# A hybrid convolution, attention and expert kernel: item 0's attentions ordered ahead of item 1's work, and a tail by batch item

## The diff under test

TensorE's program puts item 0's linear attention, its third-layer queries and its tanh scores ahead of item 1's window sums, residual, projections and tokens, and three groups of `stay_busy` calls there go; in the tail three more are shrunk. ScalarE makes the second tanh buffer wholly by itself. VectorE takes item 1's attended tokens ahead of the second list of largest sums, and applies their norm inside it. The weights of the non-local values move to another bank and to ScalarE. Behind the sorting, the sum of the product-key experts, the non-local scores, values, copies and products go by item, and the first two gate and up projections of the mixture are split into a product for each item. The diff is cut to its core; the new banks of transposes, key columns and weights (`T1_BANK`, `T2_BANK`, `WSIM_BANKS`, and `EXPERT_BANKS = (7, 5)`) are left out.

```diff
         NBUF = BUFFERS // NB
-        ACT_ADDS = [HB, HB // 2, HB // 4, 0]
+        ACT_ADDS = [HB, HB, HB // 4, 0]
         HALVES = [range(n * TPB, (n + 1) * TPB) for n in range(NB)]
...
             ln_pow(HALVES[1])
-            for b in range(0, 8):
+            for b in range(0, 6):
                 window_adds(b)
             ln_pow(HALVES[0])
-            for b in range(8, NBAT):
+            for b in range(6, NBAT):
                 window_adds(b)
             link(nc.gpsimd.tensor_tensor(spread_sum[:], ident[0:PARTS * E, 0:E], ident[0:PARTS * E, E:2 * E], ALU.add))
...
             chosen_less_largest(0)
+            ln_pow(HALVES[1])
             chosen_less_largest(1)
-            ln_pow(HALVES[1])
             probabilities(0)
             probabilities(1)
             pair_sums(2)
...
             weighted_images(5)
+            ticket = linear_attended(0)
             weighted_images(6)
+            norm_apply(ticket, t_b[:], HALVES[0])
             weighted_images(7)
-            ticket = linear_attended(0)
+            def similarity_weights(half):
+                dve.wait_ge(s["wsim_psum"], half + 1)
+                nc.vector.tensor_copy(wsim[:, half, :], bank(WSIM_BANKS[half])).then_inc(s["prep_ready"], 1)
+            similarity_weights(0)
             weighted_images(8)
-            norm_apply(ticket, t_b[:], HALVES[0])
             weighted_images(9)
             dve.wait_ge(s["qrep_ready"], 1)
             dve.wait_ge(s["kcol_ready"], 1)
-            query_key_sums(1)
+            query_key_sums(2)
             dve.wait_ge(s["wsum_used"], NBAT * TPB)
             nc.vector.tensor_copy(dcnT[:, batchcols(1)].rearrange("q (h a w) -> q a h w", a=2, w=WW),
                                   bank(7)[:, 0:TOK].rearrange("q (a h w) -> q a h w", a=2, w=WW)).then_inc(s["dcn_ready"], 1)
             with dve.If(far_v > 0):
                 far_all_shifts(1, 0)
-            query_key_sums(2)
+            query_key_sums(3)
             residual(1)
-            dve.wait_ge(s["htan_ready"], 2)
-            query_key_sums(3)
-            for half in range(2):
-                dve.wait_ge(s["wsim_psum"], half + 1)
-                nc.vector.tensor_copy(wsim[:, half, :], bank((3, 7)[half])).then_inc(s["prep_ready"], 1)
-            dve.wait_ge(s["gc_psum"], 1)
-            nc.vector.tensor_copy(gcomb[:], bank(3)[:, 0:C])
-            nc.vector.tensor_copy(cbrow[:], bank(3)[0:1, C:2 * C]).then_inc(s["prep_ready"], 1)
+            similarity_weights(1)
             ticket = attended(0)
             norm_apply(ticket, t_a[:], HALVES[0])
             dve.wait_ge(s["ln_T"], norm_tiles(2, 0) + TPB)
-            nc.vector.tensor_copy(xlT[:, 0:TOK], bank(KV_BANK[0])[:, 0:TOK]).then_inc(s["xlT0_ready"], 1)
+            nc.vector.tensor_copy(xlT[:, 0:TOK], bank(T2_BANK[0])[:, 0:TOK]).then_inc(s["xlT0_ready"], 1)
             linear_ticket = linear_attended(1)
             def lists(t, after_first=None):
...
             largest_sums(0)
             strike(0)
-            largest_sums(1)
             ticket = attended(1)
+            largest_sums(1, lambda: norm_apply(ticket, t_a[:], HALVES[1]))
             strike(1)
-            norm_apply(ticket, t_a[:], HALVES[1])
             inverse_sum(0)
             inverse_sum(1)
             lists(2)
...
             hidden(3)
-            dve.wait_ge(s["peer_psum"], TILES)
-            link(nc.vector.tensor_tensor(t_b[:], tiles4(bank(EXPERT_BANK)), t_a[:], ALU.add))
-            layer_norm(t_b[:], 1e-5)
-            dve.wait_ge(s["ln_tile"], norm_tiles(3, 1) + TPB)
-            nc.vector.tensor_tensor(t_b[:], t_b[:], xl[:, :, 0:C], ALU.add)
+            def after_experts(n):
+                some = slice(n * TPB, (n + 1) * TPB)
+                dve.wait_ge(s["peer_psum"], (n + 1) * TPB)
+                link(nc.vector.tensor_tensor(t_b[:, some], bank(EXPERT_BANKS[n])[:, 0:TOK].rearrange("q (t c) -> q t c", c=C),
+                                             t_a[:, some], ALU.add))
+                return norm_stats(t_b[:], 1e-5, HALVES[n])
+            tickets = [after_experts(n) for n in range(NB)]
+            for n in range(NB):
+                norm_apply(tickets[n], t_b[:], HALVES[n])
             for n in range(NB):
                 dve.wait_ge(s["ln_T"], norm_tiles(3, n) + TPB)
                 last = nc.vector.bn_stats(bst[:, n, :], bank((4, 3)[n])[:, batchcols(n)])
...
+            def values_copied(n):
+                some = slice(n * TPB, (n + 1) * TPB)
+                dve.wait_ge(s["gw_psum"], n + 1)
+                nc.vector.tensor_copy(gw[:, some], bank((2, 1)[n])[:, 0:TOK].rearrange("q (t c) -> q t c", c=C)).then_inc(s["gw_ready"], 1)
+            def nonlocal_attended(n):
+                some = slice(n * TPB, (n + 1) * TPB)
+                dve.wait_ge(s["prob_ready"], (n + 1) * TPB)
+                link(nc.vector.reciprocal(rsum[:, some], rsum[:, some]))
+                dve.wait_ge(s["t5_ready"], 1)
                 dve.wait_ge(s["nl_psum"], n + 1)
                 for t in HALVES[n]:
                     last = nc.vector.scalar_tensor_tensor(t_a[:, t, :], bank(NL_BANKS[n])[:, tokcols(t)], rsum[:, t:t + 1], t_b[:, t, :],
                                                           ALU.mult, ALU.add)
                     last.then_inc(s["t6_ready"], 1)
                 dve.wait_ge(s["t6_ready"], (n + 1) * TPB)
-                tickets.append(norm_stats(t_a[:], 1e-5, HALVES[n]))
-            for n in range(NB):
-                norm_apply(tickets[n], t_a[:], HALVES[n])
+                return norm_stats(t_a[:], 1e-5, HALVES[n])
+            largest_scores(0)
+            values_copied(0)
+            largest_scores(1)
+            values_copied(1)
+            first = nonlocal_attended(0)
+            second = nonlocal_attended(1)
+            norm_apply(first, t_a[:], HALVES[0])
+            norm_apply(second, t_a[:], HALVES[1])
             dve.wait_ge(s["router_psum"], 1)
             rl = bank(2)[:, 0:TILES * E].rearrange("q (t e) -> q t e", e=E)
             link(nc.vector.tensor_reduce(rden[:], rl, AX.X, ALU.max))
...
                 if adds < HB:
-                    act.wait_ge(s["hsum_ready"], b)
-                    last = nc.scalar.activation(htan[:, b % 2, adds:], hsum[:, b % 2, adds:], ACT.Tanh)
+                    act.wait_ge(s["hsum_ready"], b - 1)
+                    last = nc.scalar.activation(htan[:, b % 2, adds:], hsum[:, 1 - b % 2, adds:], ACT.Tanh)
                 last.then_inc(s["htan_ready"], 1)
             def scores_exp(n):
...
                 .then_inc(s["dcn_ready"], 1)
-            window_copy(3)
             key_logs(0)
             query_logs(0)
+            window_copy(3)
             act.wait_ge(s["zeros_ready"], 3)
             key_values(0)
             tokens_copied(0)
...
             scores_exp(1)
+            act.wait_ge(s["gc_psum"], 1)
+            nc.scalar.activation(gcomb[:], bank(6)[:, 0:C], ACT.Copy)
+            nc.scalar.activation(cbrow[:], bank(6)[0:1, C:2 * C], ACT.Copy).then_inc(s["value_weights_ready"], 1)
             exp_all(1)
             exp_chosen(0)
             exp_unchosen(0)
...
                                      bias=wt("first", "theta_b")[0:CI, :]).then_inc(s["thT_ready"], 1)
-            for t in range(TILES):
-                act.wait_ge(s["nmax_ready"], 2 * (t // 2) + 2)
-                nc.scalar.activation(prob[:, t, :], bank(3 if t < 2 else 5)[:, (t % 2) * TOK:(t % 2 + 1) * TOK], ACT.Exp,
+            def score_exp(t):
+                act.wait_ge(s["nmax_ready"], t // TPB * TPB + TPB)
+                nc.scalar.activation(prob[:, t, :], bank((3, 5)[t // TPB])[:, (t % 2) * TOK:(t % 2 + 1) * TOK], ACT.Exp,
                                      bias=nmax[:, t:t + 1], accum_out=rsum[:, t:t + 1]).then_inc(s["prob_ready"], 1)
-            act.wait_ge(s["probT_psum"], TILES)
-            nc.scalar.activation(probT[:, 0], bank(6).rearrange("q (a w) -> q a w", w=TOK), ACT.Copy)\
-                .then_inc(s["probT_first"], 1)
+            def prob_copied(n):
+                act.wait_ge(s["probT_psum"], (n + 1) * 2 * TPB)
+                nc.scalar.activation(probT[:, n], bank(6 + n).rearrange("q (a w) -> q a w", w=TOK), ACT.Copy)\
+                    .then_inc(s["probT_ready"], 1)
+            score_exp(0)
+            score_exp(1)
+            score_exp(2)
+            prob_copied(0)
+            score_exp(3)
+            prob_copied(1)
             for n in range(NB):
                 act.wait_ge(s["ln_T"], norm_tiles(4, n) + TPB)
...
             pe.wait_ge(s["winw_ready"], 3)
-            window_sums(3, range(0, 2))
             residual_product(0)
-            window_sums(3, range(2, K2))
             projections(0)
+            window_sums(3, range(0, 4))
+            key_sums(0)
+            window_sums(3, range(4, K2))
             pe.wait_ge(s["winw_ready"], TILES)
             tokens(0)
-            key_sums(0)
+            numerators(0)
             images_again(7)
```

(165 more changed lines are left out.)

31 lines of the change are left out of this document (12 added, 19 removed).

## What the kernel has to compute

```
x = x + deformable_conv(_gn(x))
# linear attention, with softplus of queries and keys
KV = einsum('bmn,bcn->bmc', K, V); norm = 1 / einsum('bnm,bm->bn', Q, K.sum(-1) + EPS)
x = x + gamma[0] * einsum('bnm,bmc,bn->bcn', Q, KV, norm)
t = _to_tokens(x)
# additive attention of _ln_t(t)
h = tanh(q[:, :, None, :] + k[:, None, :, :] + bt)
e = exp(einsum('bijq,qo->bij', h, Wa) + ba[0])
t = t + einsum('bij,bjd->bid', e / (sum(e) + EPS), x)
# experts by product keys, of _ln_t(t): top 16 of 64 keys twice, then the top 16 of their sums
sx, ix = top_k(sim[0], 16); sy, iy = top_k(sim[1], 16)
scores, pk_idx = top_k(sx[..., :, None] + sy[..., None, :], 16)
t = t + einsum('bnhk,bnhkd->bnd', softmax(scores) * gelu(x . w_down), w_up)
# non-local attention of _ln_t(t); the batch norm runs over all tokens of both items
feat = relu(gamma * (x - mean) * rsqrt(var + EPS) + beta)
attn = softmax(einsum('bqd,bkd->bqk', feat @ theta, feat @ phi))
t = t + x + (attn @ (feat @ g)) @ w + w_b        # x is _ln_t(t)
# mixture of experts of _ln_t(t): router over 16 experts, top 6, with a capacity; 2 shared experts
p = softmax(x @ router + bias); top 6 of p, gates by place in the expert's queue
t = t + shared(x) + sum(gate * (silu(x @ w_gate) * (x @ w_up)) @ w_down)
```

## Baseline

| what | value |
|---|---|
| time, median of 3 | 206.45 us (206.18 to 206.8) |
| the profiled execution | 206.14 us, span 204.4 us |
| TensorE busy | 161.1 us, 79% |
| VectorE busy | 145.5 us, 71% |
| ScalarE busy | 80.9 us, 40% |
| GpSimd busy | 59.4 us, 29% |
| mean granted TensorE clock | 0.883 |
| chain of waits by engine | PE 45%, DVE 36%, ACT 6%, POOL 5%, issue 4% |

### One profiled run, no edit

The page is one execution under the profiler, slowest core; times in us unless marked ns, Lnnn a source line. Parts: engine busy times, 40 slices in busy tenths (PEclk is TensorE's granted clock), DMA queues, the critical chain, the costliest instruction groups (busy, mean ns, idle before and its releaser), DMA issues.

```text
span 204.4 us, 2918 instructions
## 1 busy us (share of the span) xinstructions
PE 161.1 (79%) x882; PEld 98.3 (48%) x889; DVE 145.5 (71%) x721; ACT 80.9 (40%) x173; POOL 59.4 (29%) x104
## 2 busy tenths in 40 slices
PE   7889789999997989772875499201698899999993
PEld 2367559998694745431323145200544676433430
DVE  1653898991679880599999939999877465855551
ACT  4463556100631995628992128102000532522110
POOL 8691100372345800110550443534503002000000
PEclk9988969999999999998599559955556999999999
DMA  6930000000000000000000000000000000000001
GB/s 190 391 165 0 3 0 2 0 3 0 0 5 3 0 3 0 0 2 0 3 2 0 0 2 0 0 2 0 0 3 2 0 0 0 3 0 2 0 0 51
DMA packets 1283, 4.27 MB, mean 21 GB/s; under 512 B 113, under 2 KB 881, under 8 KB 1010
## 3 DMA queue, kind: packets, MB, share of 16 engines
q1 hardware_dynamic: 1120, 3.90, 5.1%
q10 hardware_dynamic: 146, 0.17, 0.3%
HBM read 3.81 MB, written 0.26 MB: 20 GB/s over the span
## 4 chain that ended last, share of the span: by engine, by line
PE 45%; DVE 36%; ACT 6%; POOL 5%; issue 4%; DMA 2%; POOLq 0%; DVEq 0%; ACTq 0%
PE ps L1202 40%; DVE simr L783 6%; DVE conv_sb L787 4%; DVE conv_sb L778 4%; DVE candr L800 3%; PE ps L1301 3%; DVE arena L812 3%; POOL gn_sh L335 2%; ACT arena L1080 2%; DVE xl L479 2%; DVE bst L468 2%; DVE arena L803 2%; DVE arena L797 2%; DMA x_sb<-x 2%; POOL rstd L358 1%
## 5 line engine op out<-in xcount | busy, mean ns | idle before, releaser
L1202 PE MATMUL ps<-idle_work 128*128 128x512 bf16 (+1 forms) x78 | 25.4, 452 | 8.7 <-DVE veps L473 5.7
L1202 PE MATMUL ps<-arena,w_first 128*32 128x256 f32 (+1 forms) x200 | 19.7, 377 | 6.1 <-ACT arena L1080 5.2
L364 POOL TENSOR_TENSOR wprod<-wprod 128x256 f32<-128x256 f32 x20 | 14.1, 727 | 27.5 <-DVE wprod L655 27.5
L358 POOL TENSOR_TENSOR rstd<-veps,neg_half 128x2 f32<-128x2 f32 x10 | 7.1, 710 | 44.2 <-DVE veps L473 44.2
L1202 PEld LDWEIGHTS ps<-idle_work 128*128 128x128 bf16 x85 | 8.9, 116 | 20.8 <-issue 9.8
L1080 ACT ACTIVATE arena<-qrep,kcol 128x256 f32<-128x256 f32 x46 | 18.8, 495 | 0.2
L1202 PE MATMUL ps<-xlT,w_moe 128*128 128x512 f32 x36 | 18.7, 620 | 0.0
L1202 PEld LDWEIGHTS ps<-arena,w_first 128*32 128x32 f32 (+1 forms) x200 | 13.3, 144 | 11.1 <-ACT arena L1080 6.5
L655 DVE TENSOR_TENSOR wprod<-ps,win_w 128x640 f32<-128x640 f32 x20 | 15.5, 816 | 3.3 <-ACT win_w L1011 1.8
L1202 PE MATMUL ps<-w_first,wprod 128*128 128x128 f32 x100 | 12.7, 276 | 0.0
L393 POOL TENSOR_TENSOR arena<-conv_sb 128x64 f32<-128x64 f32 (+5 forms) x28 | 7.2, 295 | 18.6 <-DVE conv_sb L787 18.6
(11 more groups left out here) (251 smaller groups left out, 342.3 us busy)
## 6 DMA issues: line engine op xcount, KB each, us to landing
w_moe<-pack_moe SPq DMA_DIRECT2D x1, 1728.0 KB, 10.5
w_peer<-pack_peer SPq DMA_DIRECT2D x1, 1057.5 KB, 6.8
w_conv<-pack_conv SPq DMA_DIRECT2D x1, 280.0 KB, 3.8
x_sb<-x SPq DMA_DIRECT2D x1, 256.0 KB, 3.5
out<-out_sb SPq DMA_DIRECT2D x1, 256.0 KB, 2.2
w_mid<-pack_mid SPq DMA_DIRECT2D x1, 232.0 KB, 4.8
w_first<-pack_first ACTq DMA_DIRECT2D x1, 167.0 KB, 3.3
rows<-row ACTq DMA_DIRECT2D x1, 2.8 KB
```

Source lines behind the costliest of these rows:

```text
L358: nc.gpsimd.tensor_tensor(rstd[:, tiles], veps[:, tiles], neg_half[:, tiles], ALU.pow).then_inc(s["ln_rstd"], 1)
L364: nc.gpsimd.tensor_tensor(w[:, 0:2], w[:, 0:2], w[:, 2:4], ALU.add).then_inc(s["wsum_ready"], 1)
L1202: return nc.tensor.matmul(out, lhsT, rhs, start=start, stop=stop)
```

## Measured

Run time went up by 0.99%.

The changed kernel takes 1.0099 times as long as the kernel before, with a 95% interval of 1.0057 to 1.0141: 208.95 us median against 206.32 us in the same comparison. Its profiled execution took 208.56 us (span 206.8 us), that of the kernel before 206.14 us (span 204.4 us). The executions of the changed kernel lie at 207.44, 208.56 and 209.35 us with mean granted clocks of 0.907, 0.891 and 0.875.

A forecast was written before the change was run, and what follows sets the result against it. Bounds: tanh chain before 89 us, VectorE's sorting to 151 us, then TensorE and small steps between engines. Terms -0.5 - 0.7 + 1.5 + 1.4 = +1.7 us, taken in part: 207.5 us, range 204.7 to 209.5.

The forecast's parts named there:

- non-local part: Tail: two bias products (0.46 each) and item 1's transposes behind item 0's products end item 1's attention about 1.5 us later.
- two terms of the front: Before the tail: 1.5 us gained at item 0's attention exponential, of which 0.5 us stays at 122 us.
- First stretch: Before 89 us: item 0's score products issue at once, ending ScalarE's 2.02 us idling; tanhs end no earlier; gain 1.5 us.
- The half microsecond: Before 89 us: this much gain goes to the weight product and copy now put before item 0's attended tokens.
- The late window copy: Before 89 us: tile 3's window copy, which released VectorE at 52.54, comes about 2.5 us later.
- Middle: 89 to 151 us: ScalarE's copy of normalised item 1 waits behind a GpSimd-released exponential; about 1 us lost, 0.5 gain left.
- Ahead of the batch norm: Tail's start: halving the expert sum and moving the residual sum away save about 0.7 us net.
- Router and mask: Tail: halved projections ahead of item 1's transposes and the router delay it another 1.4 us; early work ends in mask wait.

## Review

### Why the prediction was right, and which of its terms were off

The prediction was 207.5 us, slower, range 204.7 to 209.5; 208.95 us was measured (ratio 1.0099, 1.0057 to 1.0141). The direction and the causes hold. The size does not quite: a rise of 1.05 us was forecast, and the medians rose by 2.63 and the traced spans by 2.42. The term of the non-local part was too small, the sum was discounted without need, and two terms of the front came near their numbers partly by luck.

**The main cause.** The tail by item makes the kernel slower. With the tail changed alone the kernel took 1.0153 times the time before (1.0115 to 1.0192). Two parts of it carry this. The first gate and up projections in halves stood ahead of item 1's transposes and ahead of the router; put back whole behind the router they let the router's mask come 1.54 us sooner (8.11 us behind item 1's attended tokens instead of 9.65, and 8.12 before the change). The non-local attention by item put item 1's transposes, copy and product behind item 0's product: 11.66 us from the first theta product to item 1's tokens instead of 9.42, and 11.41 where the theta products ran at full clock. With both put back the ratio fell to 1.0023 (0.9991 to 1.0056), and in its trace the two intervals are as before once the time at half clock is taken off.

**First stretch: 1.5 us of gain forecast, 1.3 measured at item 0's exponential.** The step said that item 0's exponential had waited for products that stood behind item 1's projections, and that the tanhs themselves would end no earlier. They ended 0.72 us later, at 77.41 us against 76.69, which left 1.30 of the 2.02 us of wait as gain: the exponential came at 78.72 against 80.02. The half microsecond taken off for the weight product and copy ahead of item 0's attended tokens was hardly paid: these came 2.00 us behind the exponential (80.72), before 1.93 (81.95). These tokens were 1.23 us earlier than before, so two errors of opposite sign, 0.7 and 0.4 us, nearly cancelled. The late window copy was 3.2 us later than before, not 2.5.

**Middle: 0.5 us of the gain left, 0.59 measured.** VectorE did wait 0.87 us for item 1's attention, and the copy on ScalarE started at 117.19 against 117.45 before, behind an exponential that GpSimd released at 116.55. With that copy alone put ahead of the exponentials it started at 114.98, and the traced kernel took 206.35 us where the changed one took 208.56; the scores of tile 2 were copied 1.87 us earlier (119.84 against 121.71). This step was right in its mechanism: the order on ScalarE, not VectorE's, set when the similarities ran. Its number was luck in part: the similarities started only 0.27 us earlier, and the other 0.32 us came from the granted clock, which was back at full at 120.62 us against 122.57.

**Ahead of the batch norm: 0.7 us net forecast, 0.76 measured** (-1.34 to the features, +0.58 from there to the first theta product), and 0.80 with the tail alone changed (-1.21, +0.41). ScalarE began the features at 156.43, but eight idle products, at half clock, held TensorE until the theta products started at 157.63: they took 3.62 us from 154.08, where the eight of the kernel before had taken 2.41 us. I had not said that.

**Non-local part: 1.5 us of loss forecast, 2.24 measured, 1.99 of it the order's.** This term was mis-sized. Item 0's product started 8.05 us behind the first theta product instead of 6.73, and item 1's tokens 3.61 us behind that start instead of 2.69. In the first part, 0.25 us are theta and phi products at half clock, and each bias product takes 0.69 us in the trace (0.62 until the next product starts), not the 0.46 of the forecast. The forecast left some 0.6 us for the second part, which was 0.92 us longer: in front of item 1's product there are transposes (0.60 us), a copy (0.60 us) and 0.14 us from copy to product. With the tail alone changed, at full clock, the whole interval took 11.41 us against 9.42, which is the 1.99.

**Router and mask: 1.4 us forecast, 1.53 measured.** The halves were done at 177.17 us and TensorE then idled 1.77 us for the mask: their early half ended in that wait, as forecast.

**The sum.** My terms gave +1.7 us, of which I took only part, with the reason that the terms of the tail overlap. That discount was wrong: the terms of the tail lie one behind the other on one chain. With the projections alone put back whole their interval shrank by 1.54 us and the non-local one stayed (11.73 us); with the non-local part alone put back its interval shrank and the one to the mask stayed (9.64 us); with both put back both shrank. Neither part hid the other.

**The granted clock** was no term of the sum. It does not explain the difference of the two traced executions, where the changed kernel's mean was higher (0.891 against 0.883): it gave the changed kernel 0.32 us in the similarities and took 0.25 in the theta and phi products. It does widen the times: in two runs with the same program up to 149 us the clock fell to half at about 85 us, where it was full in the changed kernel's trace, and in one of them the similarities took 6.14 us instead of 3.70. With the old front and the new tail it fell at 87.10 us and they took 5.40, so the early fall is not the new order's alone. With the new front and the old tail one execution took 205.29 us and three took 208.94 to 209.06, so that the front's own worth as a median stays open, and no trace tells whether the three idle groups it dropped are the reason.

### What to carry to other kernels

Work that is split so as to start early must not stand ahead of what the next engine waits for. Before halving a product, look at what its second half runs into: here it had filled a wait for a mask, and the early half only pushed the mask back and left that wait empty. When one engine's work is moved forward, read the program order of the engine behind it too, since a copy there may stand behind something that is released much later. Terms that lie one behind the other on one chain are added up in full.

### What the runs showed of the hardware

The same TensorE program met different granted clocks in different executions. From 84 to 92 us it was 1.00 in the changed kernel's trace and 0.56 and 0.58 in the run with the non-local part alone put back, that is, part of it at 1.2 GHz instead of 2.4. The group of eight similarity products went from 3.70 to 6.14 us with it, which put item 1's exponential 3.03 us later. The Trainium skill (TensorE: Matmul & The Clock Gate, section "What's actually happening") says that the chip's activity window runs freely and doesn't begin with the kernel, so that the point of the change varies between runs of one kernel; these traces agree in that the fall comes at different places for one program.

VectorE's query and key sums took 2.17 us for eight while GpSimd was idle (the kernel before, at 72.5 us) and 3.25 us for eight while GpSimd made its tables beside the first of them until 73.66 us (the changed kernel, at 72.13). There the first two took 0.67 and 1.09 us and ended at 72.80 and 73.81, each 0.15 us behind the end of a GpSimd instruction (72.65 and 73.66); the six behind them took 0.34 us each, as those beside the idle GpSimd did. ScalarE waited 1.34 us for them. The Trainium skill (SBUF — State Buffer, section "SBUF: two separate sides") says that some VectorE modes and GpSimd take one shared pair of ports as an exclusive lock; these ends and durations agree with that, and no run here separates it from other causes.
